# Second feed-forward products split into pieces around the first dot products, and gate products spread over the second staging step of a 16-batch decoder layer

### What does this kernel compute?

```python
# attention: eight projections of x (q, 3 x k, 3 x v, gate), short convolutions, silu, then per token
for i in range(nh):                     # nh = 3
    kS = einsum('bhd,bhde->bhe', k_i, S)
    S = S + b_i * (k_i * (v_i - kS))
o = einsum('bhd,bhde->bhe', q_t, S)
o = o * rsqrt(mean(o * o) + 1e-05) * rms_weight * silu(x @ Wg)      # the gate
x = layernorm(x + o @ Wo)
x = layernorm(x + cross_attention(x, ctx))
# feed-forward
hidden = x @ W1 + b1
q = hidden + quantum_phase * w_imag * sin(theta + hidden * 0.1) * 0.1
x = layernorm(x + relu(q) @ W2 + b2)
```

### What was edited?

The second feed-forward products (hid times W2) were one block after the first dot products and norms of step -3; now quarters 0 and 1 stand ahead of the first dot products, quarter 2 between those and the norms, and quarter 3 ahead of the second dot products. The gate products (part 7) leave their place between steps -3 and -2: one bank of the four follows each of the powers 0 to 3 of step -2, and ScalarE's silu of that bank follows its copy of that power. ScalarE stages the keys and queries of chunk 0 in the middle of part 6, after the adds of the second layer norm, and no longer between the feed-forward evacuations. TensorE's wait for the first block of decays moves from ahead of step -3 to ahead of the norms. The store of the result is issued by the SyncE queue in place of ScalarE's. The products themselves are the same, and so are their number and size.

```diff
             chunks (ScalarE), in step():
                     if front:
                         power(0)
+                        if c == 1 - SLOTS:
+                            gate_out(b, 0)
                     if stage and q > 0:
                         stage_kq(b, q, (2, 3))
                     if front:
                         power(1)
+                        if c == 1 - SLOTS:
+                            gate_out(b, 1)
...
+            def first_keys(b):
+
+                act.wait_ge(s["yln_v"], 3 * TT * b - TT)
+                stage_kq(b, 0)
+
+            def gate_out(b, q):
+
+                act.wait_ge(s["proj_ps"], PARTS * BANKS * b + BANKS * EARLY + q + 1)
+                A(gate[:, 2 * q:2 * q + 2, :], bank[GATE_BANKS[q]][:].rearrange("p (j t) -> p j t", t=T), ACT.Silu).then_inc(s["raw_a"], 1)
...
                 evacuate(0)
                 evacuate(1)
-                if more:
-                    stage_kq(b + 1, 0)
                 sine(0)
...
-                part(b + 1, 6, late=lambda: tail_x2(b))
-                tail_ffn(b, more)
+                part(b + 1, 6, mid=lambda: first_keys(b + 1), late=lambda: tail_x2(b))
+                tail_ffn(b)
                 decays(b + 1)
                 act.wait_ge(s["x2b_p"], 2 * b + 2)
                 chunks(b + 1, FIRST_STEP)
-                part(b + 1, EARLY)
-                store(b)
...
             chunks (TensorE), in step():
                     if front:
                         powers(0)
+                        if c == 1 - SLOTS:
+                            part(b, EARLY, banks=(0,))
...
                     if front:
                         powers(1)
+                        if c == 1 - SLOTS:
+                            part(b, EARLY, banks=(1,))
                     if stage:
+                        if c == -SLOTS and mid:
+                            mid(0, 1)
                         dots(q, 0)
+                        if c == -SLOTS and mid:
+                            mid(2)
                     if back:
                         across()
                     if stage:
+                        if c == -SLOTS:
+                            pe.wait_ge(s["eseg_a"], 4 * b + 1)
                         norms_k(q)
                         norms_q(q)
                     if front:
                         powers(2)
+                        if c == 1 - SLOTS:
+                            part(b, EARLY, banks=(2,))
...
                     if front:
                         powers(3)
+                        if c == 1 - SLOTS:
+                            part(b, EARLY, banks=(3,))
                     if back:
                         values(1)
                     if stage:
                         if c == -SLOTS and mid:
-                            mid()
+                            mid(3)
                         dots(q, 1)
...
                 for c in steps:
                     if c == -SLOTS:
-                        pe.wait_ge(s["eseg_a"], 4 * b + 1)
                         if mid:
                             pe.wait_ge(s["hid_a"], 4 * b)
...
-            def tail_ffn_out(b, more):
+            def tail_ffn_out(b, more, quarters):
                 pe.wait_ge(s["w_in0"], weights(b, PARTS + 1) if more else FIRST + ROUND * b + 16)
                 pe.wait_ge(s["hid_a"], 4 * b + 4)
-                for q in range(4):
+                for q in quarters:
                     pe.wait_ge(s["act_v"], 4 * b + q + 1)
...
-                chunks(b + 1, FIRST_STEP, lambda: tail_ffn_out(b, more))
-                part(b + 1, EARLY)
+                chunks(b + 1, FIRST_STEP, lambda *quarters: tail_ffn_out(b, more, quarters))
```

More of the change, by code:

```diff
@@ L264, in load_weights, with store @@
                 sp.dma_start(w_part[e][:], a["w_parts"][n]).then_inc(s[f"w_in{e}"], 16)
+            def store(b):
+                sp.wait_ge(s["x3_v"], 2 * b + 4)
+                sp.dma_start(out[bass.ds(b, 1)].rearrange("b (t p) d -> (b p) t d", p=P), x3[:]).then_inc(s["stored"], 16)
             load_x(0, x_new, "x_in")
@@ L300, in _ @@
                 load_x(b + 1, x_tok[:], "res_in")
+                store(b)
             sp.wait_ge(s["o_ps"], CH * BATCHES - SLOTS + 1)
@@ L303, in _ @@
                 load_weights(n)
+            store(BATCHES - 1)
+            sp.wait_ge(s["stored"], 16 * BATCHES + 16)
         @block.gpsimd
@@ new lines, in part @@
+                for q in range(BANKS):
+                    act.wait_ge(s["proj_ps"], PARTS * BANKS * b + BANKS * n + q + 1)
+                    src = bank[4 + q][:].rearrange("p (j t) -> p j t", t=T)
+                    for j in range(2):
+                        i = n * H + 2 * q + j
+                        ins = A(co[:, i, :], src[:, j, :], ACT.Copy, scale=conv_w[:, i, CONV - 1:CONV])
+                    ins.then_inc(s["raw_a"], 1)
+                    if mid and q == 1:
+                        mid()
@@ new lines, in part @@
+                if n > 0 or not first(b):
+                    act.wait_ge(s["add_p"], ADDS * ((PARTS - 1) * b + n))
+                act.wait_ge(s["pad_v"], b + 1)
+                for j in range(POOL_TILES):
+                    i = n * H + H - POOL_TILES + j
+                    for k in range(CONV - 1):
+                        late_by = CONV - 1 - k
+                        ins = A(tap[k][:, j, late_by:], src[:, j, 0:T - late_by], ACT.Copy, scale=conv_w[:, i, k:k + 1])
+                ins.then_inc(s["prod_a"], 1)
@@ L525, in decays @@
+                if late:
+                    late()
             def decays(b):
@@ L651, in step @@
                         power(2)
+                        if c == 1 - SLOTS:
+                            gate_out(b, 2)
                     if state:
@@ L658, in step @@
                         power(3)
+                        if c == 1 - SLOTS:
+                            gate_out(b, 3)
                     if back:
@@ L726, in tail_x2, with tail_ffn @@
                 A(x2T.rearrange("p k t -> p (k t)"), bank[2][:], ACT.Copy).then_inc(s["x2T_a"], 1)
-            def tail_ffn(b, more):
+            def tail_ffn(b):
                 def evacuate(q):
@@ L756, in tail_ffn @@
                 sine(3)
-            def store(b):
-                act.wait_ge(s["x3_v"], 2 * b + 4)
-                act.dma_start(out[bass.ds(b, 1)].rearrange("b (t p) d -> (b p) t d", p=P), x3[:]).then_inc(s["stored"], 16)
             def between(b, more):
@@ L799, in _ @@
             chunks(0, FIRST_STEP)
-            part(0, EARLY)
             with act.Fori(0, (BATCHES - 1) // UNROLL) as i:
@@ L806, in _ @@
             between(BATCHES - 1, False)
-            act.wait_ge(s["stored"], 16 * BATCHES + 16)
         @block.tensor
@@ L833, in conv_done, with part @@
                     pe.wait_ge(s["prod_a"], parts + 1)
-            def part(b, n, mid=None):
+            def part(b, n, mid=None, banks=range(BANKS)):
                 e = n % 2
@@ L844, in part @@
                         pe.wait_ge(s["vx_v"], 2 * b)
-                for q in range(BANKS):
+                for q in banks:
                     if n > 0:
@@ L1267, in between @@
                     tail_ffn(b, more)
-                    tail_ffn_out(b, more)
+                    tail_ffn_out(b, more, range(4))
                     return
```

### What does the profiler show before the change?

How to read it: one execution, slowest core, us unless ns; L and a number is a source line. 1 busy time by engine, 2 the same in 40 slices (tenths; PEclk the granted TensorE clock), 3 DMA queues, 4 the chain that set the end, 5 groups by cost and what they waited for, 6 DMA issues and landing times.

```text
span 4854.9 us, 168704 instructions
## 1 busy us (share of the span) xinstructions
PE 4178.6 (86%) x67680; PEld 3601.4 (74%) x67680; DVE 3386.3 (70%) x9400; ACT 2792.7 (58%) x7540; POOL 2066.2 (43%) x2135
## 2 busy tenths in 40 slices
PE   6988979889798887988979888898888989889796
PEld 5877868677686776877768677686776868778685
DVE  5776767766677666776767767678676686767775
ACT  4655646556465564665646556466564655556563
POOL 3634435344353443535335353353533435345361
PEclk8998979989799898997979889798897988989888
DMA  3010110101102011020110201102011020110100
GB/s 116 13 64 24 40 57 12 64 25 40 58 12 69 19 40 58 12 73 16 40 57 12 73 17 43 55 15 70 16 48 50 15 70 16 48 50 23 64 6 20
DMA packets 42273, 196.62 MB, mean 40 GB/s; under 512 B 5744, under 2 KB 20352, under 8 KB 20864
## 3 DMA queue, kind: packets, MB, share of 16 engines
q1 hardware_dynamic: 37120, 181.31, 11.0%
q10 hardware_dynamic: 4352, 4.20, 0.3%
HBM read 181.29 MB, written 4.19 MB: 38 GB/s over the span
## 4 chain that ended last, share of the span: by engine, by line
PE 66%; issue 13%; ACT 8%; DVE 8%; POOL 3%; DMA 1%; SPq 0%; ACTq 0%; POOLq 0%; DVEq 0%
PE bank L857 12%; PE bank L936 6%; PE bank L1029 5%; PE bank L1037 5%; PE bank L1076 4%; PE bank L970 4%; PE bank L1058 3%; PE bank L1241 3%; PE bank L1068 2%; PE bank L888 2%; ACT state_all L520 2%; DVE co L1381 2%; PE bank L1049 2%; PE bank L918 2%; PE bank L1009 2%
## 5 line engine op out<-in xcount | busy, mean ns | idle before, releaser
L857 PE MATMUL bank<-xT,w_part 128*128 128x256 f32 x4096 | 1007.7, 407 | 60.3 <-DVE co L1381 57.7
L857 PEld LDWEIGHTS bank<-xT,w_part 128*128 128x128 f32 x4096 | 828.0, 205 | 208.3 <-DVE co L1381 78.2
L1381 DVE SCALAR_TENSOR_TENSOR co<-bank,conv_w,co 128x253 f32<-128x253 f32 (+2 forms) x2016 | 796.0, 468 | 39.4 <-ACT co L508 39.2
L508 ACT ACTIVATE co<-bank,conv_w 128x256 f32<-128x256 f32 x896 | 365.4, 482 | 472.5 <-PE bank L857 472.0
L324 POOL TENSOR_TENSOR state_all<-state_all 128x512 f32<-128x512 f32 x112 | 141.9, 1267 | 835.5 <-ACT state_all L520 835.5
L970 PE MATMUL bank<-desk 32*32 32x64 f16 (+1 forms) x15360 | 279.1, 192 | 162.5 <-DVE desk L1465 96.4
L577 ACT ACTIVATE desk<-bank 96x256 f16<-96x256 f32 x512 | 193.2, 377 | 380.5 <-PE bank L970 378.9
L1465 DVE STREAM_TRANSPOSE desk<-desk 96x256 f16<-96x256 f16 x512 | 223.3, 436 | 247.9 <-ACT desk L577 240.6
L970 PEld LDWEIGHTS bank<-desk 32*32 32x32 f16 x15360 | 201.1, 96 | 242.3 <-issue 212.3
L936 PE MATMUL bank<-space 128*96 128x128 f32 x1536 | 261.2, 325 | 104.7 <-ACT desk L533 93.4
L1458 DVE SCALAR_TENSOR_TENSOR x_both<-bank,bneg,space 96x128 f32<-96x128 f32 x768 | 214.2, 338 | 171.3 <-PE bank L936 170.3
(11 more groups left out here) (248 smaller groups left out, 10446.8 us busy)
## 6 DMA issues: line engine op xcount, KB each, us to landing
w_part<-in_w_parts SPq DMA_DIRECT2D x160, 1024.0 KB, 4.9
state_all<-in_x SPq DMA_DIRECT2D x16, 256.0 KB, 2.8
x_tok<-in_x SPq DMA_DIRECT2D x16, 256.0 KB, 2.7
out_x<-x ACTq DMA_DIRECT2D x16, 256.0 KB, 2.2
ctx_sb<-in_ctx SPq DMA_DIRECT2D x16, 77.0 KB
w_o<-in_w_o SPq DMA_DIRECT2D x1, 1024.0 KB, 5.1
xwq<-in_xwq SPq DMA_DIRECT2D x1, 512.0 KB, 6.3
xwk<-in_xwk SPq DMA_DIRECT2D x1, 512.0 KB, 6.2
```

The source lines that it names most:

```text
L508: ins = A(co[:, i, :], src[:, j, :], ACT.Copy, scale=conv_w[:, i, CONV - 1:CONV])
L857: ins = MM(bank[GATE_BANKS[q] if n == EARLY else 4 + q][:, T * j:T * j + T], w_part[e][:, k, o:o + DH], xT[:, k, :], start=(k == 0), stop= ...
L1381: v.scalar_tensor_tensor(o, src[:, j, 0:T - late_by], conv_w[:, tile, k:k + 1], o, ALU.mult, ALU.add).then_inc(s["tap_v"], 1)
```

### How long did it take before?

| what | value |
|---|---|
| time, median of 3 (lowest to highest) | 4876.49 us (4873.54 to 4880.48) |
| profiled execution: its time / its span | 4856.81 us / 4854.9 us |
| TensorE matmuls (PE) busy | 4178.6 us, 86% |
| VectorE (DVE) busy | 3386.3 us, 70% |
| ScalarE (ACT) busy | 2792.7 us, 58% |
| GpSimd (POOL) busy | 2066.2 us, 43% |
| chain that ended last | PE 66%, issue 13%, ACT 8%, DVE 8%, POOL 3% |
| mean granted TensorE clock | 0.881 of full speed |

### What was expected?

At batch boundaries TensorE was taken as bound by its program order and the waits between stages. 5.5 + 3.5 - 3 - 3 + 2 = 5 us, times 15 = 75 us, took 4876 to about 4801 us, range 4755 to 4850.

### Did it help?

The edit saved 2.3% of the run time.

The kernel after took 4761.70 us (median of 4 runs, 4753.94 to 4767.31) against 4875.01 us for the kernel before on the same chip (4 runs, 4870.97 to 4880.48): ratio 0.9766, 95% interval 0.9748 to 0.9783, so 113 us less. The two profiled executions differ by 89.4 us of span (4854.9 to 4765.5): the one of before, 4856.81 us, was 18 us quicker than its timed median, and the one of after, 4767.31 us, 6 us slower. The traces thus account for 89 of the 113 us.

The account below looks back on a forecast made before the run.

Parts of the forecast that it names:

- The gap ahead of the first dot products: Batch boundary: some 5 us of second feed-forward products fill TensorE's 6.23 us idleness; second dot products end 5 to 6 us earlier.
- The 1 us taken back for a later end of part 6: End of part 6: the table load and key staging moved there delay it, costing 1 us a boundary.
- ScalarE's part: Ahead of the first dot products: ScalarE reaches the sines earlier, its 1.28 us table load and key staging moved to part 6.
- From the second dot products through the powers: Second place, end of gates to the powers of step -2: terms +3.5, -3, -3 and +2 us a boundary.
- ScalarE's earlier copy of power 0: Ahead of power 1: without the gates the copy follows the staging directly, 3 to 4 us earlier, +3.5 in the sum.
- the gate pieces between the powers: Step -2: four pieces of 1.8 us each, about one fitting into the wait, the rest costing some 3 us net.
- those at the lower clock: Step -2: gate pieces near the 1.2 GHz level cost up to 3.5 us each, taking 3 us more.
- a clock that returns sooner: Step -2: denser work brings TensorE's clock back sooner and repays about 2 us.

### Why was the prediction right in its direction and range, and too small in its gain?

The main cause of the 113 us (4875.0 to 4761.7 us, ratio 0.9766, 95% interval 0.9748 to 0.9783) is that the second feed-forward products fill TensorE's idleness ahead of the first dot products of a batch. The trace before puts 93.4 us in 15 boundaries down to their wait for ScalarE's exponentials; after, none is left. With only the feed-forward pieces and the store on the SyncE queue left of the change, the kernel took 4769.4 us against 4867.1 (ratio 0.9804, 0.9766 to 0.9841). The prediction was 4801 us, a gain of 5 us a boundary or 75 us; 4761.7 us lies near the lower end of its range.

**The gap ahead of the first dot products: right mechanism, term too small.** The prediction let some 5 us of the second feed-forward products fall into TensorE's gap of 6.23 us ahead of the first dot products and had the second dot products end 5 to 6 us earlier (5.5 in the sum). Measured from the first feed-forward products it is 32.35 - 25.17 = 7.2 us, 108 us in 15 boundaries. The whole gap of 6.2 us was filled, as quarters 0 and 1 (5.41 us) started right behind the decay sums. The first dot products then took 1.04 us in place of 2.02 us, the clock not having fallen. The 1 us taken back for a later end of part 6, the projections into which the key staging moved, was not paid: from the attention values ahead of the last products of part 6 to the first feed-forward product it took 16.10 us before (949.20 to 965.30) and after (933.34 to 949.44).

The fall of the clock is what the Trainium skill, "TensorE: Matmul & The Clock Gate", section "HAM oscillation — how this bites in real kernels", describes: waits between bursts of products make each next burst start cold. The trace agrees, with 2.02 us behind the wait and 1.04 us without it.

**ScalarE's part was over-counted.** The prediction had the earlier sines, by the moved key staging and its 1.28 us table load, among the reasons why this gap would close. They overlap with the pieces. With the keys put back alone the kernel took 4753.1 us (ratio 0.9756, 0.9729 to 0.9784), no slower. Only with the feed-forward products in one block do the earlier keys count: with them the idleness ahead of the first dot products was 3.37 us in place of 6.23, and the kernel took 4787.9 us against 4834.8 without them, both with the gates spread. Two cures of one wait do not add up.

The Trainium skill, "ScalarE: Activation LUTs", section "What ACT_TABLE_LOAD costs", gives a table switch about 1283 ns for the load and about 1380 ns for a drain. In the trace before, the load agrees, 1.28 us; the drain is not there, as the load starts at 972.33 us, 0.02 us behind an evacuation, and the next silu at 973.62 us. The measurement decides: this switch cost 1.3 us.

**From the second dot products through the powers: near zero as forecast, but by other terms, which is luck.** The prediction summed +3.5 for ScalarE's earlier copy of power 0, -3 for the gate pieces between the powers, -3 for those at the lower clock and +2 for a clock that returns sooner: -0.5. From the last of the second dot products to the error products of step -1 it took 22.99 us before and 23.64 us after, -0.65 (the prediction's count from the start of the second dot products gives nearly the same, -0.7). The copy came earlier by 1.8 us in eleven boundaries and by 1.0 us in the four where the hardware loops, which take three batches a round, turn back; 1.6 us in the mean, not 3 to 4. The gates' silus had kept ScalarE for 2.06 us; its table load of 1.28 us and five silus of the staging still stand ahead of the copy. Power 1 started 1.45 us earlier, and from there to the error products it took 2.2 us longer, where the prediction had 4.

What it did not see is the wait that the gates had covered. Power 0 waits for VectorE's transpose, which stands behind the last layer norm; the gates used to run under that wait at full clock in 7.07 us. Spread, they leave it open, 5.93 us idle in every boundary, and the first piece then runs at the lower clock (3.75 to 3.78 us). In the eleven boundaries gain and loss cancel (22.5 us before, 22.4 after); in the four others 24.3 us became 27.0. There ScalarE's idleness at the turn of the loop, 1.8 us before, was 2.8 to 3.0 us after; TensorE then stood idle between the first two gate pieces, and the second piece and the dot products behind it ran at the lower clock (3.78 and 1.9 us, against 2.5 to 2.7 and 1.04 us in the eleven). With the gates put back alone the kernel took 4772.6 us (ratio 0.9803, 0.9777 to 0.9830), which its interval does not tell from the kernel after.

**What the sum left out.** It took nothing from the chunk steps behind the boundary, which hold the same instructions in both kernels. The gates' move without pieces and keys gained 33 us (4834.8 against 4867.5 us, ratio 0.9938, 0.9914 to 0.9961), and its trace has the gain wholly there: 7 steps of 80 in place of 16 took 20 us or more, the median of the others being 16.5 to 16.6. In the kernel after, this counts for little: 12 us less in all steps 0 to 4, against 16 us more in step -1 and from step 5 to the feed-forward products. With the feed-forward products put back alone, steps 0 to 4 took 24 us less than in the kernel after and hid nearly half of the loss of 54 us in the boundary: 4787.9 us, only 26 us more than the kernel after. Why the gates' place changes the number of slow steps is not shown: 32 empty instructions of TensorE at each boundary left the time where it was (ratio 0.9996, 0.9977 to 1.0016).

Of the 113 us timed, the profiled executions show 89, of which the boundary gives 98 and the rest of the program takes back 9. The other 24 us are the distance of the two profiled executions from their timed medians, 18 us below it before and 6 us above it after.

### What carries over to other kernels?

Where an engine idles at a fixed wait and a block of ready work stands just behind it, cut the block by the readiness of its inputs and put the pieces ahead of the wait: here this alone was worth 2%. Before moving a block away, look at which wait it covers; the gates lay over a layer norm, and moving them opened that wait (5.93 us a boundary) while the copy that it was to speed up came only 1.6 us earlier. When a change cures one wait in two ways, count the wait once. And in a looped program compare a boundary with and without the turn of the loop before one of them is taken for all.

### What did the runs show of the hardware that was not expected?

Short pauses cost more than their length. A pause of TensorE of 1.15 us within dense 32x32 products was followed by a granted clock of 0.50 for the next 6 us window, and the chunk step took 22.1 us where the median of the steps without such a loss is 16.6.

Chunk steps 0 to 4 took 18.7 us or more 16 times before, 7 times with the gates' move alone, 15 times after and 19 times with the pieces alone, though they hold the same instructions in all four. In 54 of these 57 a pause of over 0.5 us, put down to "issue", stood in the step or in the 2 us ahead of it.

The pauses go with the reading of the program. Each of the 24 pauses over 0.9 us in the trace before ended 1.2 to 2.1 us after a 16 KB read of the queue "instruction" had ended, and so did each of the 114 in all eight traces, where one moment of nine picked at random would. In the trace before there are 556 such reads, so most of them hold nothing up; which do, and why, stays open.

At the turn of a hardware loop ScalarE idled 1.8 us before and 2.8 to 3.0 us after, each of the four times.
